# Moving the quantisation of attention's values beside the product-key routing, with identity products on TensorE in three waits

**Trace summary.** One profiled execution on the slowest core, in us unless ns is written; L12 is line 12 of the kernel. 1 busy time (PEld: TensorE's weight loads), 2 busy tenths in 40 slices (PEclk: granted clock), 3 DMA queues, 4 the chain that ended last, 5 costly groups with the idle time before them and its releaser, 6 DMA issues. The chain is left out here.

```text
span 1762.1 us, 34252 instructions
## 1 busy us (share of the span) xinstructions
PE 1438.1 (82%) x11492; PEld 972.0 (55%) x11492; DVE 1334.9 (76%) x3008; ACT 864.4 (49%) x1384; POOL 363.1 (21%) x604
## 2 busy tenths in 40 slices
PE   3566988999866588888878888888899999999990
PEld 1222457677654255555545555454665578888880
DVE  7889868787859799999989999999782133434446
ACT  5300211111116699999988989899221123333330
POOL 0000013232320311111111111111006724344340
PEclk9689989999988699999999999999979999999995
DMA  4120099000022699999989999999405256577767
GB/s 119 48 96 1 9 283 145 19 13 19 15 88 70 126 190 169 188 180 189 183 159 181 179 190 174 190 168 161 96 16 192 97 169 202 170 241 223 268 234 247
DMA packets 546621, 251.40 MB, mean 143 GB/s; under 512 B 466193, under 2 KB 529810, under 8 KB 545330
## 3 DMA queue, kind: packets, MB, share of 16 engines
q1 hardware_dynamic: 518562, 218.65, 59.7%
q0 software_dynamic: 8976, 24.65, 3.7%
q10 hardware_dynamic: 18944, 6.29, 1.7%
HBM read 130.42 MB, written 58.06 MB: 107 GB/s over the span
## 5 line engine op out<-in xcount | busy, mean ns | idle before, releaser
L1216 DVE TENSOR_SCALAR_CACHE_REDUCE c_scores<-c_psS,c_sq 128x1024 f32<-128x1024 f32 x256 | 313.3, 1279 | 19.4 <-POOL c_sq L1115 11.0
L1216 DVE TENSOR_SCALAR_CACHE_REDUCE ctxT<-c_psS,c_sq 128x1024 f32<-128x1024 f32 x256 | 313.7, 1278 | 6.6 <-PE c_psS L1025 5.2
L1025 PE MATMUL c_psS<-c_kh,c_qh 48*128 48x512 bf16 x1024 | 201.4, 396 | 115.8 <-DVE c_scores L1216 60.5
L1184 ACT ACTIVATE c_counts<-c_scores,c_row 128x2048 int16<-128x2048 f32 x128 | 255.6, 1997 | 20.7 <-DMA c_countsD<-c_counts 15.4
L1184 ACT ACTIVATE c_counts<-ctxT,c_row 128x2048 int16<-128x2048 f32 x128 | 255.6, 1997 | 13.4 <-DMA c_countsD<-c_counts 12.1
L1052 PE MATMUL c_psO<-c_countsD,c_vh 128*32 128x128 f16 x3072 | 215.0, 220 | 0.0
L1120 POOL TENSOR_SCALAR c_row<-c_row 128x1 f32<-128x1 f32 x256 | 73.4, 287 | 550.6 <-DVE c_scores L1216 281.3
L1724 PE MATMUL d_psH<-d_colsT,d_wide 128*128 128x128 f32 x1476 | 186.0, 276 | 0.1
L1052 PEld LDWEIGHTS c_psO<-c_countsD,c_vh 128*32 128x32 f16 x3072 | 184.1, 97 | 0.0
L1724 PEld LDWEIGHTS d_psH<-d_colsT,d_wide 128*128 128x128 f32 x1476 | 174.2, 189 | 0.6 <-issue 0.5
L1025 PEld LDWEIGHTS c_psS<-c_kh,c_qh 48*128 48x128 bf16 x1024 | 48.5, 93 | 217.8 <-DVE c_scores L1216 102.7
(11 more groups left out here) (254 smaller groups left out, 2213.2 us busy)
## 6 DMA issues: line engine op xcount, KB each, us to landing
d_wide<-in_wide_d SPq DMA_DIRECT2D x123, 624.0 KB
d_xn_all<-sorted_x SPq DMA_DIRECT2D x123, 130.0 KB
sorted_x<-zeros SPq DMA_DIRECT2D x1, 15744.0 KB, 61.1
ctxT<-sorted_y SPq DMA_DIRECT2D x16, 512.0 KB
c_qh<-c_qT SPq DMA_DIRECT2D x14, 384.0 KB, 5.2
keys<-pk_packed ACTq DMA_DIRECT2D x16, 256.0 KB, 2.8
c_qT<-c_staged SPq DMA_DIRECT2D x16, 256.0 KB, 2.8
c_countsD<-c_counts SPq DMA_TRANSPOSE x256, 4.1
```

The source lines that it names most:

```text
L1025: nc.tensor.matmul(psS[:, half, r * BLK:(r + 1) * BLK], qh[rows, q, u, i * P:(i + 1) * P], kh[rows, q, u, half * BLK:(half + 1) * BLK], st ...
L1184: nc.scalar.activation(counts[:, j % RING, :], score_row(j), ACT.Exp, bias=row[:, j % RING, 2:3], scale=-1.0, accum_out=sums[:, q, place:p ...
L1216: nc.vector.tensor_scalar(score_row(j)[:, half * HALFW:(half + 1) * HALFW], psS[:, half, :], sq[:, q, 1, i, u:u + 1], None, ALU.mult, ALU. ...
```

**Old kernel.**

| what | value |
|---|---|
| median of three runs | 1762.45 us (1760.7 to 1763.61) |
| the profiled execution's own time | 1763.83 us |
| span of its trace | 1762.1 us |
| busy: TensorE / VectorE / ScalarE / GpSimd | 82% / 76% / 49% / 21% |
| VectorE busy between 160 and 200 us (routing) | 39.06 us of 40 |
| VectorE busy between 500 and 540 us (entry of attention) | 22.00 us of 40 |
| TensorE's granted clock in those two stretches | 0.96 and 0.75 |

**Task.**

```
x = x + wkv_recurrence(layernorm(x), ctx)
x = x + product_key_ffn(layernorm(x))          # 4 heads, 2 x 128 keys, top 8 of each, top 8 of the 64 sums
x = x + quantised_cross_attention(layernorm(x), ctx)
        # q = fq(q / 4) and k = fq(k) along the head dimension, v = fq(v) along the tokens
        # attn = fq_unsigned(softmax(q k^T)); out = (attn v) Wp + bp; 16 heads of 16
x = x + routed_ffn(layernorm(x))               # 60 experts, top 4, and one shared expert
fq(x) = round(x / s) * s,  s = max(|x|) / 127
```

**Modification.** The values are loaded already in the routing block of the product-key stage. VectorE finds their scales after the keys of its third tile, GpSimd rounds them in eight parts, TensorE turns them beside the scores of tiles 8 to 15, ScalarE copies them to SBUF and one transfer stores them to DRAM, from which attention's first block loads them in final form. In the same routing block the normalisation of the tiles and the sums of the pairs go from VectorE to GpSimd, and the largest sums of a tile are taken after the largest keys of the next. In attention's first block the widening of the quantised queries goes from ScalarE to GpSimd, the scaling of the query weights by 0.25 is folded into the score's scale, the zeroing of `vh` is done there instead of in the second block, and the wait for the last stores of queries, with the load of their second half, goes to the second block; the scaling of `wp` goes from VectorE to GpSimd in the second block. TensorE multiplies the identity into a bank that nobody reads at the start of the first blocks of the product-key (32 times), attention (40) and experts' stage (28), and in the last one twice after each tile's logits.

```diff
+def keep_busy(nc, ident, bank, count):
+
+    table = ident[:, :].bitcast(BF16)
+    for _ in range(count):
+        nc.tensor.matmul(bank[:, 0:2 * P], table[:, 0:P], table, start=True, stop=True)
...
+            sp.dma_start(v_raw[:, :, :], g["values_d"].rearrange("(c p) t -> p c t", p=P)).then_inc(g["v_in"], 16)
             sp.dma_start(downT[:, :, :], g["pk_downT_d"].rearrange("(c p) e -> p c e", p=P)).then_inc(s["wide_in"], 16)
             sp.dma_start(up[:, :, :], g["pk_up_d"].rearrange("(r p) c -> p r c", p=P)).then_inc(s["wide_in"], 16)
+            sp.wait_ge(s["v_back"], TILES)
+            sp.dma_start(g["turned_d"].rearrange("p (i d) -> p i d", d=DIM), v_turned[:, :, :]).then_inc(g["v_saved"], 16)
+            sp.wait_ge(g["v_saved"], 32)
...
+            def norm(i):
+                if i >= 4:
+                    pool.wait_ge(s["transposed"], tiles_done + i - 3)
+                nc.gpsimd.tensor_scalar(xn[:, i % 4, :], resid[:, i, :], mv[:, i, 0:1], work[:, 2, i:i + 1],
+                                        ALU.subtract, ALU.mult).then_inc(s["normed"], 1)
+
+            def pair_sums(i):
+
+                pool.wait_ge(s["scores_used"], i + 1)
+                pair = top_v[:, i % 2, :, :].rearrange("p (h z) k -> p h z k", z=2)
+                nc.gpsimd.tensor_tensor(sums[:, i % 2, :, :, :],
+                                        pair[:, :, 0, :].unsqueeze(3).to_broadcast([P, PK_HEADS, PK_TOP, PK_TOP]),
+                                        pair[:, :, 1, :].unsqueeze(2).to_broadcast([P, PK_HEADS, PK_TOP, PK_TOP]), ALU.add).then_inc(s["paired"], 1)
+
+            def round_values(k, c):
+                part = slice(k * BLK, (k + 1) * BLK)
+                pool.wait_ge(s["v_scaled"], 1)
+                link(nc.gpsimd.tensor_scalar(v_raw[:, c, part], v_raw[:, c, part], v_scale[:, c, 2:3], ROUND, ALU.mult, ALU.add))
+                nc.gpsimd.tensor_scalar(v_int[:, c, part], v_raw[:, c, part], ROUND, None, ALU.subtract).then_inc(s["v_ready"], 1)
+
+            pool.wait_ge(s["rstd_ready"], 1)
+            for i in range(NORMED_AHEAD):
+                norm(i)
+            for i in range(TILES):
+                if i + NORMED_AHEAD < TILES:
+                    norm(i + NORMED_AHEAD)
+                if V_SCALED_AT <= i < V_SCALED_AT + CH * BLKS:
+                    round_values((i - V_SCALED_AT) // CH, (i - V_SCALED_AT) % CH)
+                pair_sums(i)
...
+            def keep_values(v):
+                act.wait_ge(s["v_tr"], v + 1)
+                nc.scalar.activation(v_turned[:, v, :], psD[:, v % 2, 0:P].bitcast(BF16), ACT.Copy).then_inc(s["v_back"], 1)
...
+            norm_statistics(nc, dve, link, stats, mv, work, s["var"], s["std"], layer, s["rstd_ready"])
+
+            def largest_keys(i):
...
-                link(nc.vector.tensor_tensor(sums[:, :, :, :],
...
+            def largest_pairs(i):
+                dve.wait_ge(s["paired"], i + 1)
...
+            def value_scales():
+                dve.wait_ge(g["v_in"], 16)
+                for c in range(CH):
+                    last = nc.vector.tensor_reduce(v_scale[:, c, 0:1], v_raw[:, c, :], AX.X, ALU.max, apply_absolute_value=True)
                 link(last)
+                link(nc.vector.tensor_scalar(v_scale[:, :, 1], v_scale[:, :, 0], 1.0 / 127.0, 1e-8, ALU.mult, ALU.max))
+                nc.vector.reciprocal(v_scale[:, :, 2], v_scale[:, :, 1]).then_inc(s["v_scaled"], 1)
+
+            for i in range(TILES):
+                largest_keys(i)
+                if i:
+                    largest_pairs(i - 1)
+                if i == V_SCALED_AT - 1:
+                    value_scales()
+            link(largest_pairs(TILES - 1))
...
+            def turn_values(v):
+                pe.wait_ge(s["v_ready"], CH * (v * P // BLK + 1))
+                if v == 0:
+                    pe.wait_ge(s["tables"], 1)
+                if v >= 2:
+                    pe.wait_ge(s["v_back"], v - 1)
+                for c in range(CH):
+                    last = nc.tensor.transpose(psD[:, v % 2, 0:P].bitcast(BF16)[:, c * P:(c + 1) * P],
+                                               v_pairs[:, c, v // 2, :, v % 2] if v < 2 * PAIRED else v_int[:, c, v * P:(v + 1) * P],
+                                               v_identb[:, :])
+                last.then_inc(s["v_tr"], 1)
+
+            keep_busy(nc, ident, psD[:, 0, :], 32)
...
+                if j >= V_TURNED_AT:
+                    for v in range(2 * (j - V_TURNED_AT), 2 * (j - V_TURNED_AT + 1)):
+                        turn_values(v)
             pe.wait_ge(s["wide_in"], 32)
+            pe.wait_ge(s["v_back"], TILES)
...
+            sp.dma_start(values[:, :, :, :].rearrange("p c z d -> p (c z d)"), g["turned_d"]).then_inc(g["v_in"], 16)
...
-            for slot in range(STAGED):
-                sp.wait_ge(s[f"rows_out{slot}"], TILES // STAGED * 16)
-            for r in range(2):
-                load_queries(sp, 0, r, slice(TOKENS // 2, TOKENS), "q_late")
...
+            link(nc.gpsimd.memset(vh[:, :, :, :, :, :], 0.0))
+            pool.wait_ge(s["consts"], 1)
+            for i in range(TILES):
+                pool.wait_ge(s["quantised"], i + 1)
+                if i >= 2:
+                    pool.wait_ge(s["rows_tr"], i - 1)
+                nc.gpsimd.tensor_copy(qrows[:, i % 2, :, 0:K3].rearrange("p h (j d) -> p h j d", j=3),
+                                      q_int[:, i % 2, :, :].unsqueeze(2).to_broadcast([P, HEADS, 3, HD])).then_inc(s["q_rows"], 1)
...
-            act.wait_ge(s["w_in"], 32)
-            nc.scalar.activation(wq[:, :, :], wq[:, :, :], ACT.Copy, scale=0.25).then_inc(s["w_scaled"], 1)
-            nc.scalar.activation(bq[:, :], bq[:, :], ACT.Copy, scale=0.25).then_inc(s["w_scaled"], 1)
...
-            def largest_values(c):
-                dve.wait_ge(s["v_in"], 16)
-                link(nc.vector.tensor_reduce(v_scale[:, c, 0:1], vT[:, c, :], AX.X, ALU.max, apply_absolute_value=True))
-
-            def scale_values():
-                link(nc.vector.tensor_scalar(v_scale[:, :, 1], v_scale[:, :, 0], 1.0 / 127.0, 1e-8, ALU.mult, ALU.max))
-                link(nc.vector.reciprocal(v_scale[:, :, 2], v_scale[:, :, 1]))
-
-            def round_values(c):
-                link(nc.vector.tensor_scalar(vT[:, c, :], vT[:, c, :], v_scale[:, c, 2:3], ROUND, ALU.mult, ALU.add))
-
-            def store_values(c):
-                nc.vector.tensor_scalar(v_int[:, c, :], vT[:, c, :], ROUND, None, ALU.subtract).then_inc(s["v_ready"], 1)
-
-            def scale_projection():
-                dve.wait_ge(s["late_in"], 32)
-                for c in range(CH):
-                    nc.vector.tensor_scalar(wp[:, c, :], wp[:, c, :], v_scale[:, c, 1:2], COUNT_UNIT, ALU.mult, ALU.mult)
...
+                link(nc.vector.tensor_scalar(scale, m[:, 0, :], 1.0 / 127.0, 4e-8, ALU.mult, ALU.max))
...
-                if i >= TILES // 2:
-                    for v in (2 * i - TILES, 2 * i - TILES + 1):
-                        dve.wait_ge(s["v_tr"], v + 1)
-                        nc.vector.tensor_copy(values[:, v // 2, v % 2, :], psV[:, v % 2, 0:P].bitcast(BF16)).then_inc(s["v_back"], 1)
...
-            pe.wait_ge(s["w_in"], 32)
-            pe.wait_ge(s["w_scaled"], 1)
-            pe.wait_ge(s["consts"], 1)
-
+            keep_busy(nc, ident, psQ[:, 1, :], 40)
...
+                nc.gpsimd.tensor_scalar(sq[:, q, :, :], q_scale[:, :, pair * 2:pair * 2 + 2], -0.25, None, ALU.mult).then_inc(s["scale_ready"], 1)
...
-            nc.gpsimd.memset(vh[:, :, :, :, :, :], 0.0).then_inc(s["pool_chain"], 1)
-            pool.wait_ge(s["pool_chain"], 1)
...
+            pool.wait_ge(g["v_in"], 32)
             load(0)
             load(1)
             pool.wait_ge(s["late_in"], 32)
+            for c in range(CH):
+                nc.gpsimd.tensor_scalar(wp[:, c, :], wp[:, c, :], v_scale[:, c, 1:2], COUNT_UNIT, ALU.mult, ALU.mult).then_inc(s["biased"], 1)
...
+            for slot in range(STAGED):
+                sp.wait_ge(s[f"rows_out{slot}"], TILES // STAGED * 16)
+            for r in range(2):
+                load_queries(sp, 0, r, slice(TOKENS // 2, TOKENS), "q_late")
...
+            keep_busy(nc, ident, psT[:, 1, :], 28)
...
+                    keep_busy(nc, ident, idle, 2)
```

More of the change, by code:

```diff
@@ L40 @@
 SLOTS = 8
+PAIRED = TILES // 8
 BLOCKS = (TOKENS * MOE_TOP + MOE * (P - 1)) // P
@@ L62, in counter, with norm_statistics @@
     return link
-def norm_statistics(nc, dve, link, stats, mv, work, var_ready, std_ready, layer):
+def keep_busy(nc, ident, bank, count):
+    table = ident[:, :].bitcast(BF16)
+    for _ in range(count):
+        nc.tensor.matmul(bank[:, 0:2 * P], table[:, 0:P], table, start=True, stop=True)
+def norm_statistics(nc, dve, link, stats, mv, work, var_ready, std_ready, layer, ready=None):
     for i in range(TILES):
@@ L76, in norm_statistics @@
     link(nc.vector.tensor_scalar(work[:, 3, :], work[:, 3, :], -0.5, 1.5, ALU.mult, ALU.add))
```

(97 more changed lines are left out.)

17 lines of the change are left out of this document (1 added, 16 removed).

**Forecast.** The prediction took VectorE to bound the product-key routing, with all changes on the serial path. Its terms, -8 -1 -11 -5 -4, summed to -29 us, giving 1734 us, range 1725 to 1744.

**After the run.** The kernel now needs 1.6% less time.

The kernel takes 1732.62 us in the median of four runs (1731.31 to 1734.77), beside 1761.58 us for the kernel before in the runs it is compared with: a ratio of 0.984, 95% interval 0.9817 to 0.9863 (clear of no change), or 29 us less. The profiled execution took 1731.35 us, its span is 1729.6 us.

A forecast was written before the change was run, and what follows sets the result against it.

The forecast's parts named there:

- The routing gains about 8 us: Product-key routing: VectorE saves about 13 us over 16 tiles and gains two value reductions at 2.3 us each, net -8.
- The routing's start gains 1 us by the identity products: Routing's entry: identity products bring TensorE to full clock before the first scores but delay the first transposes, counted -1 us.
- Attention's first query tile comes near 525.5 instead of 530.2: Attention's prologue: without the values' load and reduction, the first query tile starts near 525.5 us instead of 530.2.
- Its tiles need 2.45 us each because three engines are near 2.2 us: Attention's query tiles: about 2.45 us each, three engines near 2.2, ending near 565 us instead of 575.6, -11 us.
- The idle time before the scores shrinks by 5 us: Attention: scores no longer wait for the last store and the memset; 11.03 us of idle shrink by about 5.
- The experts' routing gains 4 us at full clock: Experts' routing: tiles go from 1.17 to near 0.85 us with TensorE warm, -5, less 1 for the warming products.
- The sum of 29 us: Whole kernel: -8 -1 -11 -5 -4 = -29 us, giving 1734 us.
- The strongest way to the other side: Routing and attention: GpSimd and VectorE disturb each other, tiles over 3.5 us, identity products delay; about 1768 us; slower 0.02.

**Why the prediction was right, and where its terms were not.**

The main cause is VectorE's freed time. It set the pace of the routing (39.06 of 40 us busy before) and stood in the way of attention's queries, and three groups of moves took work from it (the first two below) or the waits that held it up (the third). Put back one at a time into the new kernel (1732.6 us), they cost: the values' scaling, rounding and copying in attention's first block 11.2 us (1743.9 us); the routing's normalisation and pair sums 13.0 us (1745.6 us); the widening of the queries on ScalarE with the late wait and the zeroing 8.5 us (1741.1 us). Taking out the identity products instead gave 1730.4 us, 2.2 us less. Together 30.5 us, of 29 measured. The sum is a check of size only: the groups meet in attention's first block, and each median rests on four executions that scatter over 3 to 5 us. The folded factor of 0.25 and the scaling of `wp` were never put back, so no run shows their share.

- **The routing gains about 8 us, since VectorE saves 0.8 us a tile and takes on the values' scales.** Right: the searches of 16 tiles went from 97.9 to 89.2 us. The normalisation costs GpSimd 1.23 us against VectorE's 0.41, yet GpSimd stayed ahead: it waited 43.1 us for VectorE before the sums.
- **The routing's start gains 1 us by the identity products.** Wrong in sign: the first key search came 10.9 us after the block's start, 10.4 before. What the forecast left out is the slower normalisation, 1.23 us on GpSimd for the first tile where VectorE needed 0.41: in the three new kernels without the routing's products (none at all, experts' only, attention's only) the search came after 11.5, 11.0 and 11.0 us. The products gave part of that back. TensorE ran its first scores at full clock (3.70 us for eight products instead of 5.87), but began its transposes only when the 32 identity products were over, 6.3 us into the block and not 4.3; with them the search came after 10.9 us, and after 10.4 in another run with the same routing block, so they give 0.1 to 1.1 us.
- **Attention's first query tile comes near 525.5 instead of 530.2, 4.7 us sooner.** Right: 5.3 us sooner after its block's first statistic.
- **Its tiles need 2.45 us each because three engines are near 2.2 us; with the earlier start -11 us.** The term was mis-sized, and its premise did not hold. The tiles need 2.07 us, and 18.5 us were gained by the last tile. In the middle tiles VectorE is busy 1.93 us of a tile and never waits for another engine for over 0.1 us, TensorE is busy 1.75, ScalarE 1.30 and GpSimd 0.95: only VectorE is near the pace. With the widening back on ScalarE (busy 2.03 us a tile, still not full) the same kernel alternated between 2.07 and 3.11 us (38.8 us for all tiles, against 31.8). Taking 0.84 us from ScalarE removed not a share of its time but a wait in a ring of three engines.
- **The idle time before the scores shrinks by 5 us.** Right and a little more: 11.9 to 5.3 us from the last query tile to the first scores.
- **The experts' routing gains 4 us at full clock.** Nearly: 26.9 to 23.8 us, with 0.83 us a tile where TensorE was warm. In this trace the granted clock fell to 0.57 for 4 us, about 1 us after TensorE had waited 2.07 us for VectorE. The wait alone does not explain it: in the new kernel with the widening on ScalarE, the late wait and the zeroing put back the same stage had a wait of 1.94 us, the clock stayed at 1.00, and the logits took 22.2 us; in the one with the experts' products only they took 25.1. So the gain lies between 1.8 and 4.7 us by execution. "TensorE: Matmul & The Clock Gate" in the Trainium skill, Part 1, describes two clock levels set by how busy the engine has been; the trace agrees, with 0.50 in these stretches without the products and 1.00 around the dip with them.
- **The sum of 29 us.** Met partly by compensation. The stretches that the change acts on gained 36.4 us (0.5 lost, then 8.7, 5.3, 13.2, 6.5 and 3.1 gained), some 7 more than forecast, all of it up to attention's last tile (18.5 where 11 were forecast); the other terms' errors nearly cancel. The other stretches took 3.9 us more, of which 2.7 in attention's loop and output. By medians the kernel gained 29.0 us, by these two traces 32.5. That the total fell on the forecast is luck; that it came from the stages and the waits named is not.

The strongest way to the other side had been that GpSimd and VectorE disturb each other. They do, but in two spots. Beside two memsets of GpSimd VectorE's tiny scaling took 2.58 us (0.84 beside one, 0.29 at the start of the routing). And in the kernel with the values back the three passes over them that fell beside a cast of GpSimd took 1.85 us each, against 1.29 for the one that did not and 1.22 to 1.29 in the kernel before. "SBUF — State Buffer" in the Trainium skill, section "SBUF: two separate sides", says that the two engines share a port pair, which GpSimd, or VectorE in some of its modes, holds for a whole instruction while the other waits. The first case agrees: the scaling ended at 514.21 us, the memset at 514.19.

What stays open: the identity products showed 4.6 us of local gain between the two traces and none in the time. Attention's loop took 679 to 681 us in the traces without the routing's products and 683 to 686 in those with them. Attention's products are cleared as far as one trace shows, since with them alone the loop took 679.0 us; the routing's were not tested alone.

**What to carry to other kernels.**

Price a move by the engine that sets the pace of the stage it leaves and of the stage it enters: three times slower on an idle engine cost about 1 us at the stage's entry here and nothing after it, while 0.84 us on ScalarE cost 0.5 us a tile through a ring of waits although ScalarE was never full. Ask of every wait at a block's end whether the next block's first work needs it. Warming TensorE's clock with idle products is worth trying only where TensorE then bounds the stage; judge it by the whole time, not by the stretch.

**What the runs showed of the hardware that I had not expected.**

- A VectorE operation of 16 elements a partition lasted 2.58 us because two memsets of GpSimd in a row, at 510.64 and 512.38 us, lie beside it; it ended with the second. With one memset it took 0.84 us. From the block's first statistic to the normalisation it took 5.19 us after, 3.44 before. But this delay did not reach the first query tile: in the new kernel with the widening, the late wait and the zeroing put back, where `vh` is zeroed a block later, the normalisation began 3.45 us after the first statistic and the first query tile came after 8.12 us all the same, since the first transposes stood behind the 40 identity products in both (6.03 us into the block). Each hides the other. Without the products, but with both memsets, the tile came after 8.99 us; an estimate from these numbers is 8.99 - 1.75 = 7.2 us with neither, which no run tried.
- GpSimd against VectorE depends on the operation: 1229 to 409 ns for a subtract and multiply with two per-partition operands (3.0 times), 626 to 405 ns for an addition of 256 elements (1.5 times). "GPSIMD Engine Reference" in the Trainium skill, section "Elementwise — side-by-side cycle accounting", gives 1.96 times for an addition of 2048 elements; no run here has that size.
- The 28 identity products of the experts' block ran at full clock throughout (3.22 us, 0.12 us each). The 32 of the routing had a mean granted clock of 0.55 and took 6.46 us, 0.20 us each. The time just before them tells the two apart: TensorE's granted clock was 1.00 from 1234 to 1238.7 us, but 0.50 from 85 to 88.7 us. The wait right before the products was nearly the same (1.23 and 1.54 us).
